# A split fp32 product of twelve matmuls, with its four remainder matmuls moved to the end

**Profile.** The page is one execution under the profiler, slowest core; times in us unless marked ns, Lnnn a source line. Parts: engine busy times, 40 slices in busy tenths (PEclk is TensorE's granted clock), DMA queues, the critical chain, the costliest instruction groups (busy, mean ns, idle before and its releaser), DMA issues. The chain is left out here.

```text
span 1022.7 us, 8679 instructions
## 1 busy us (share of the span) xinstructions
PE 838.8 (82%) x3072; PEld 555.1 (54%) x3072; DVE 766.1 (75%) x618; ACT 433.7 (42%) x511; POOL 76.8 (8%) x38
## 2 busy tenths in 40 slices
PE   0125394887999999898989999999999888888886
PEld 0112142343444445566666767787887666666664
DVE  5895976748364366979796979786888778888875
ACT  0000000000000113645555566665768777777774
POOL 0000000000000001010101010101010221222110
PEclk9977696989999999999999999999999999999998
DMA  8999999999999989989988988898999989999920
GB/s 365 421 422 421 421 421 421 393 371 404 383 419 422 422 326 377 365 340 366 361 318 320 379 316 340 335 383 345 377 369 387 364 328 353 345 348 352 347 94 21
DMA packets 58218, 364.63 MB, mean 357 GB/s; under 512 B 6464, under 2 KB 6848, under 8 KB 16064
## 3 DMA queue, kind: packets, MB, share of 16 engines
q1 hardware_dynamic: 49824, 349.26, 86.7%
q10 hardware_dynamic: 8352, 14.81, 3.9%
HBM read 356.71 MB, written 7.34 MB: 356 GB/s over the span
## 5 line engine op out<-in xcount | busy, mean ns | idle before, releaser
L429 DVE TENSOR_TENSOR tile_lo<-tile,tile_hi 128x2048 fp32r<-128x2048 f32 x169 | 383.9, 2288 | 79.7 <-ACT tile_hi L563 79.4
L563 ACT ACTIVATE tile_hi<-tile 128x2048 fp32r<-128x2048 f32 x169 | 319.1, 1912 | 119.0 <-PE acc L726 80.6
L726 PE MATMUL acc<-tile_lo,factors 128*128 128x512 f32 x676 | 272.3, 403 | 46.5 <-DVE tile_lo L429 46.3
L720 PE MATMUL acc<-tile_hi,factors 128*128 128x512 f32 x704 | 280.8, 399 | 1.7 <-DVE factors L421 1.7
L722 PE MATMUL acc<-tile_hi,factors 128*128 128x512 f32 x704 | 274.8, 390 | 0.0
L708 PE MATMUL acc<-tile,scaled 128*128 128x512 f32 x456 | 207.2, 607 | 43.1 <-DMA tile<-adj_t 43.1
L378 DVE TENSOR_TENSOR sums<-sums,tile 128x2048 f32<-128x2048 f32 x86 | 197.0, 2291 | 12.3 <-DMA tile<-adj_t 10.7
L726 PEld LDWEIGHTS acc<-tile_lo,factors 128*128 128x128 f32 x676 | 126.7, 187 | 102.5 <-DVE tile_lo L429 77.8
L708 PEld LDWEIGHTS acc<-tile,scaled 128*128 128x128 f32 x456 | 87.1, 195 | 148.1 <-issue 102.4
L720 PEld LDWEIGHTS acc<-tile_hi,factors 128*128 128x128 f32 x704 | 132.3, 188 | 30.7 <-DVE factors L421 5.2
L722 PEld LDWEIGHTS acc<-tile_hi,factors 128*128 128x128 f32 x704 | 132.3, 188 | 29.2 <-issue 1.7
(11 more groups left out here) (50 smaller groups left out, 352.8 us busy)
## 6 DMA issues: line engine op xcount, KB each, us to landing
tile<-adj_t SPq DMA_DIRECT2D x299, 1024.0 KB, 7.1
tile_by_factors<-adj_t SPq DMA_DIRECT2D x21, 1024.0 KB, 14.9
tile_by_hi<-adj_t SPq DMA_DIRECT2D x9, 1024.0 KB, 13.1
xt_in<-x_t SPq DMA_DIRECT2D x16, 256.0 KB, 11.5
sums<-x ACTq DMA_DIRECT2D x16, 256.0 KB, 6.3
out<-sums ACTq DMA_DIRECT2D x16, 256.0 KB, 6.5
xt_in<-parked ACTq DMA_DIRECT2D x12, 256.0 KB, 6.3
parked<-whole_t ACTq DMA_DIRECT2D x6, 256.0 KB, 7.5
```

What stands on the lines that cost most here:

```text
L429: nc.vector.tensor_tensor(tile_lo[slot_of[t, j]][:, :], tile(t, j), tile_hi[n % HI][:, :].bitcast(f32), ALU.subtract).then_inc(lo_ready, 1)
L563: nc.scalar.activation(tile_hi[n % HI][:, :], tile(t, j), ACT.Copy).then_inc(hi_ready, 1)
L720: nc.tensor.matmul(bank, lo, tile_hi[n % HI][:, columns], start=(first and k == 0), stop=False, skip_group_check=again)
L726: mm = nc.tensor.matmul(bank, hi, tile_lo[slot][:, columns], start=False, stop=(last and k == KB - 1), skip_group_check=again)
```

**Starting point.**

- time, median of 3 runs: 1024.67 us (1023.43 to 1028.29)
- the profiled execution's own time: 1024.46 us
- its span: 1022.7 us
- granted TensorE clock, mean: 0.955
- busy: PE, PEld: 838.8 us (82%), 555.1 us (54%)
- busy: DVE, ACT, POOL: 766.1 us (75%), 433.7 us (42%), 76.8 us (8%)
- DMA: 364.63 MB, mean 357 GB/s

**Computes.**

```python
deg = jnp.sum(adj, axis=1)
d = deg ** (-0.5)
d = jnp.where(jnp.isinf(d), 0.0, d)
adj_norm = d[:, None] * adj * d[None, :]
out = adj_norm @ (x @ weight) + bias
y = x + out
m, v = jnp.mean(y, -1), jnp.var(y, -1)
return (y - m[:, None]) / jnp.sqrt(v[:, None] + 1e-5)
```

**Change tried.** The three matmuls of a block k were issued together, with the wait for the remainder behind the first two matmuls of block 0. Now the eight matmuls on `tile_hi` are issued first, for all four blocks, then comes the wait for the remainder, then the four matmuls on `tile_lo`. The matmuls themselves, their number and all other engines' programs stay as they are.

```diff
                 pe.wait_ge(hi_ready, n + 1)
                 for k in range(KB):
                     lo, hi = (factors[:, j, part, k, :] for part in (0, 1))
-                    columns = slice(k * TILE, (k + 1) * TILE)
-                    nc.tensor.matmul(bank, lo, tile_hi[n % HI][:, columns], start=(first and k == 0), stop=False,
-                                     skip_group_check=again)
-                    nc.tensor.matmul(bank, hi, tile_hi[n % HI][:, columns], start=False, stop=False,
-                                     skip_group_check=again)
-                    if k == 0:
-                        pe.wait_ge(lo_ready, n + 1)
-                    mm = nc.tensor.matmul(bank, hi, tile_lo[slot][:, columns], start=False,
-                                          stop=(last and k == KB - 1), skip_group_check=again)
+                    moving = tile_hi[n % HI][:, k * TILE:(k + 1) * TILE]
+                    nc.tensor.matmul(bank, lo, moving, start=(first and k == 0), stop=False, skip_group_check=again)
+                    nc.tensor.matmul(bank, hi, moving, start=False, stop=False, skip_group_check=again)
+                pe.wait_ge(lo_ready, n + 1)
+                for k in range(KB):
+                    mm = nc.tensor.matmul(bank, factors[:, j, 1, k, :], tile_lo[slot][:, k * TILE:(k + 1) * TILE],
+                                          start=False, stop=(last and k == KB - 1), skip_group_check=again)
                 mm.then_inc(multiplied, 1)
```

**Forecast.** The prediction took TensorE to pace the split products, with DMA and VectorE limiting the gain: about 18 us behind 800 us plus 8 us before 600 us, 26 us in all, so 999 us, range 982 to 1016 us.

**Effect.** The edit hardly moved the run time (-0.44%).

The kernel with the remainder matmuls last takes 1020.02 us (1015.25 to 1023.35, 20 runs) against 1024.44 us (1021.38 to 1029.68, 20 runs) before: ratio 0.9956, 95% interval [0.9942, 0.9971]. That is 4.4 us less, where 26 us were forecast.

The account below looks back on a forecast made before the run.

Parts of the forecast that it names:

- the pricing of the waits: From 400 us on: remainder may come 1.36 us later, so perhaps 40 of 46 us of TensorE's waits go, on wait rows alone.
- the premise that TensorE paces all split products: About 400 to 1000 us: TensorE paces the 176 split products, each twelve matmuls 0.23 us apart, 2.7 us in all.
- 18 us of gain in the last step: Behind 800 us: about 18 us gained, as rounds of 14 us against about 11.6 us of TensorE work shrink.
- the restart behind a wait: At each vanished TensorE wait: 0.50 us instead of 0.23, some 0.25 us saved each, up to 15 us more.
- The DMA as a limit: Around 850 us: by the DMA share of 0.93, a round of four products can hardly go below 13 us.
- The 8 us ahead of 600 us: From 400 to 600 us: 8 us gained from fewer remainder waits, limited by DMA and VectorE, 80 to 87 per cent busy.
- Between 600 and 750 us: Forecast for 600 to 800 us: nothing changes, as almost no waits for the remainder lie there.
- The sentence on the other side: Whole kernel: DMA and in-order VectorE and ScalarE set rounds, TensorE's wait only moves; 1026 us; chance within 0.5% 0.11.

**Why the prediction was wrong.**

**What decided the outcome: the last quarter of the kernel is not paced by TensorE.** In the last step, whose split products run from about 750 us on, every four products share a round with the normalization of a row block (12 such rounds lie between 797 and 975 us), and the shortest round closes over ScalarE's rounding of a tile, two VectorE remainders, the residual and variance, GpSimd's inverse root (3.0 us), the shift, ScalarE's scaling and the issue of the store: 14.07 us, before and after. Longer rounds, four of 12 before and seven after, are longer by VectorE's wait for an earlier store to land (3.8 and 5.2 us in all). TensorE is in neither. With the new order put in that stretch alone the kernel took 1025.49 us against 1024.33 us (ratio 1.0008 [0.9995, 1.002]). With the old order kept there and TensorE made to wait for the remainder ahead of all twelve matmuls, it took 1022.28 us, no slower. With the inverse root no longer waited for (the scaling takes the variance in its place), the shortest round fell to 13.09 us and the kernel from 1020.02 to 1007.45 us. What the new order did gain, 4.4 us (1024.44 to 1020.02 us), comes from the 99 split products ahead of the last step: with the order changed there alone the kernel took 1018.11 us.

**The step that failed** was the pricing of the waits, and behind it the premise that TensorE paces all split products. The prediction took TensorE's 46.3 us of waiting for the remainder as time that the kernel would get back when the wait moves 1.36 us later. It read a round of 14 us at 850 us against 11.6 us of TensorE work, and let the DMA alone limit how far the round could shrink. That gave 18 us of gain in the last step; it was none. The waits are TensorE arriving early at a loop that others close. The 9 us that went there came back elsewhere: TensorE waits for the rounded tile (5.9 us, none before) and ScalarE waits for VectorE's residual ahead of the squares (23.3 us, 10.3 us before).

**A smaller misreading** is the restart behind a wait, priced at 0.25 us because the first matmul's record lasts 0.50 us. The next matmul starts 0.34 us after it (712.77 to 713.11 us), where 0.23 us is usual, so the restart itself costs 0.11 us. This was not what moved the forecast.

**The DMA as a limit.** The prediction held that the DMA engines, 0.93 busy, would hardly let the round go below 13 us. The change never brought it near that. With the root taken out the shortest rounds ran at 13.09 us, so the share of 0.93 was no obstacle down to there, and below it nothing was tested. Where the DMA does lie on the path is in a single small transfer: VectorE's wait for a store to land makes eight of those 12 rounds longer, by 7.5 us in all.

**The 8 us ahead of 600 us** were about right in size, but the waits did not shrink as the prediction had it, so that is partly luck. The order changed in steps 9 to 15 alone, the 99 split products ahead of the last step, gave 1018.11 us, 6.2 us less (ratio 0.994 [0.9927, 0.9954]); in the traces the lead of the kernel after was 5.5 us at the 52nd split product, 593.2 us in the kernel before. Late in a step VectorE alternates a sum and a remainder, and TensorE gets one remainder in 4.4 us for 2.7 us of work. These are VectorE's rows before, with the sums of whole tiles for the degrees between the remainders:

```profile
428.41 2.29 DVE L429 TENSOR_TENSOR tile_lo<-tile,tile_hi 128x2048 fp32r<-128x2048 f32 x1
430.61 2.28 DVE L378 TENSOR_TENSOR sums<-sums,tile 128x2048 f32<-128x2048 f32 x1
432.82 2.29 DVE L429 TENSOR_TENSOR tile_lo<-tile,tile_hi 128x2048 fp32r<-128x2048 f32 x1
435.02 2.28 DVE L378 TENSOR_TENSOR sums<-sums,tile_by_factors 128x2048 f32<-128x2048 f32 x1
```

The wait of TensorE in that run of products stays in size: 1.35 to 1.39 us in the old order,

```profile
430.75 0.50 PE L726 MATMUL acc<-tile_lo,factors 128*128 128x512 f32 x1 [1.35 <-DVE tile_lo L429]
...
435.16 0.50 PE L726 MATMUL acc<-tile_lo,factors 128*128 128x512 f32 x1 [1.39 <-DVE tile_lo L429]
```

and 1.37 to 1.39 us in the new one,

```profile
429.81 1.19 PE L724 MATMUL acc<-tile_lo,factors 128*128 128x512 f32 x4 [1.37 <-DVE tile_lo L429]
434.21 1.20 PE L724 MATMUL acc<-tile_lo,factors 128*128 128x512 f32 x4 [1.39 <-DVE tile_lo L429]
```

TensorE asks for the remainder 1.36 us later in its work and still finds it missing just as long, since the product before also ended that much earlier. Only the last product of such a run hands the time on to what follows: the last of step 9 ended 2.48 us behind its remainder before and 1.09 us behind it after. The first product of a step hands some on too, as it no longer waits: the first of step 9 took 3.93 us before and 3.17 us after (an end is the last matmul's start and 0.23 us). Some of it is lost again: up to 750 us the wait for the remainder fell by 7.5 us, but TensorE's wait for the factors that VectorE finishes at the start of each step grew by 4.2 us. How much lasts through a step is not shown product by product. With the 21 additions of whole tiles in steps 9 to 15 cut to one column the kernel took 1016.83 us, not shown to differ from 1020.02 us, so VectorE is at most a small part of the pace there.

**What held.** Between 600 and 750 us, with hardly a wait for the remainder, hardly anything was gained: the lead was 5.5 us at 588 us and 6.1 us at 740 us, counted in the kernel after. The sentence on the other side, that the in-order work of VectorE and ScalarE sets the rounds and TensorE's wait only moves to the rounded tile, is what happened in the last step, where the wait for the rounded tile came up. The prediction gave that mechanism the whole kernel and 1026 us, and too small a chance; and it did not name GpSimd's root, on which the loop closes.

The Trainium skill, "Perfetto Trace Analysis", section "Identifying the Most-Contended Engine", says to take the engine with the highest occupancy first, and to judge TensorE's headroom by its weight loads, or by its share of peak arithmetic, and not by its matmul rows. By that TensorE (63 per cent weight loads from 800 to 900 us after the change) stands behind VectorE (80 per cent) and ScalarE (74 per cent), and the runs agree that TensorE was not the one to help. But none of them is full there: GpSimd, at 21 per cent, was the one whose 3.0 us in each round, once nobody waited for them, gave 12.6 us. The section "Optimization Strategy" of the same page tells how to find that: take the gaps of the chosen engine within the stretch and look for the instruction that ends each. The trace agrees: VectorE's gap ahead of the shift, 0.90 us in the round at 864 us and 14.0 us in 16 waits, is ended by GpSimd's root.

**What to carry to other kernels.**

A wait row tells where an engine idles, not what its end is worth. Before pricing it, close the loop: take one period of the stretch, go from an instruction back to the one that released it until the same instruction of the period before is reached, and see which engines add up to the period; a wait of an engine that is not among them is slack. In a run of products fed by a slower engine, letting the consumer wait later does not shorten each wait (1.35 to 1.39 us before, 1.37 to 1.39 us after); here it paid at the ends of the run. An engine of 20 per cent busy time can sit on the loop, so a short operation on it whose result is waited for can be worth more than the largest idle row. Price its removal by what comes into the loop in its place: 3.0 us of root taken out shortened the round by 0.98 us, as a remainder of 2.2 us had lain under it.

**What the runs showed beyond that.**

- GpSimd's power on 128x4 values stands as 2.98 us in the trace, and the wait behind it was real: 3.01 us from its start to VectorE's shift, once per round, 0.90 us of them with VectorE idle, and the kernel 12.6 us shorter without it on the way.
- Twelve matmuls that alternate lo factor, hi factor, hi factor and the same twelve with the last four grouped issue at the same pace: 0.23 us apart, 399, 391 and 400 ns mean per record after, 399, 390 and 403 ns before. So the order itself neither costs nor saves anything measurable in TensorE's pace.
- A store of 256 KB takes 6.9 us in the median from issue to landing in these rounds, in the kernel before and the kernel after. VectorE needs its buffer again 7.6 us after the issue, so only the slow ones are felt: four of 12 rounds before, seven after, each longer by 0.1 to 1.3 us. With a third buffer VectorE could write before that store has landed; no run tried it.
- Letting TensorE wait ahead of all twelve matmuls in the last step was no loss, and the measured ratio of 0.9972 [0.9954, 0.999] says a small gain. What gives it stays open; the traced execution of that kernel (1026.06 us) was its slowest and does not show it.
